# Eight-core adaLN block: SP's x2 stores and residual loads one slot later in the slot schedule

### What does this kernel compute?

```python
# sa, ca, ga, sb, cb, gb: six rows of silu(c) @ wmod; ga, gb with |.| kept >= 0.25
h = _layernorm(x) * (1 + ca) + sa
x = x + ga * attn(h)          # x2: chunks of 12 queries, 24 keys, relative positions, output product @ Wpost.T
h = _layernorm(x) * (1 + cb) + sb
x = x + gb * ffn(h)           # the f32 output
# ffn(x): x_prev = x shifted down by one row, mixed into x:
#   xr = mu_r * x + (1 - mu_r) * x_prev ;  xk likewise
#   out = sigmoid(xr @ W_r.T) * (square(relu(xk @ W_k.T)) @ W_v.T)
```

### What was edited?

The store of a tile is issued two slots behind the slot of its second output product in place of one, and the residual load of the next but one tile three slots behind that product in place of two. No work is added or left out.

```diff
+XST, RLD = 2, 4
...
             for b in range(5):
                 for tl, at in POSTS[b]:
-                    if s == BASE[b] + at + 1:
+                    if s == BASE[b] + at + XST:
                         store_x2(tl)
-                    if s == BASE[b] + at + 3:
+                    if s == BASE[b] + at + RLD:
                         load_res(tl + 2)
```

### Where does the old version spend its time?

The page is one execution under the profiler, slowest core; times in us unless marked ns, Lnnn a source line. Parts: engine busy times, 40 slices in busy tenths (PEclk is TensorE's granted clock), DMA queues, the critical chain, the costliest instruction groups (busy, mean ns, idle before and its releaser), DMA issues.

```text
span 605.4 us, 10085 instructions; the slowest of 8 cores (594.3 to 605.4 us)
## 1 busy us (share of the span) xinstructions
PE 502.1 (83%) x3192; PEld 280.8 (46%) x3192; DVE 376.6 (62%) x654; ACT 247.2 (41%) x522; POOL 69.9 (12%) x102
## 2 busy tenths in 40 slices
PE   1107699986876799998899798799979999999996
PEld 1103256554633455555455455455435454545452
DVE  5875003589352667478965458945498878866263
ACT  2121930223743572345445542354406354544421
POOL 4026000001111111011201120001010101000000
PEclk9999899988889699999999999989999999999999
DMA  8999995898889568194892773445836262402021
GB/s 231 304 313 155 161 163 87 213 307 227 240 154 207 165 190 244 68 276 144 225 300 62 104 209 124 159 142 113 222 70 230 53 209 53 144 21 104 2 106 39
DMA packets 45187, 98.95 MB, mean 163 GB/s; under 512 B 18736, under 2 KB 19376, under 8 KB 45136
## 3 DMA queue, kind: packets, MB, share of 16 engines
q1 hardware_dynamic: 36880, 81.13, 44.7%
q0 software_dynamic: 8256, 17.18, 16.9%
HBM read 89.62 MB, written 17.81 MB: 177 GB/s over the span
## 4 chain that ended last, share of the span: by engine, by line
PE 56%; DVE 14%; DMA 14%; issue 9%; ACT 4%; SPq 1%; DVEq 1%; POOL 1%; ACTq 0%; POOLq 0%
PE PD L339 11%; PE PD L452 7%; PE PAV L452 6%; PE PD L350 5%; PE PD L428 5%; PE PD L440 4%; PE PSC L452 4%; DMA xc<-x_in 3%; PE PAV L440 3%; DMA x2d<-xc 2%; DMA st<-wcol 2%; ACT h L900 2%; DMA wt<-wmod 2%; PE PSC L440 2%; PE PD L419 2%
## 5 line engine op out<-in xcount | busy, mean ns | idle before, releaser
L339 PE MATMUL PD<-h,wt 128*128 128x420 bf16 (+2 forms) x592 | 116.1, 351 | 11.2 <-ACT q L886 5.7
L339 PEld LDWEIGHTS PD<-h,wt 128*128 128x128 bf16 x592 | 57.3, 100 | 58.0 <-issue 18.3
L350 PE MATMUL PD<-wt,h 128*120 128x512 bf16 (+1 forms) x320 | 76.5, 394 | 0.0
L1058 POOL TENSOR_TENSOR mv<-mv,c_nh 128x1 f32<-128x1 f32 (+1 forms) x34 | 33.6, 989 | 327.2 <-DVE mv L570 327.2
L428 PE MATMUL PD<-wt,av 128*128 128x512 bf16 (+1 forms) x264 | 61.9, 385 | 0.0
L669 DVE TENSOR_SCALAR k<-PD 128x420 bf16<-128x420 f32 (+1 forms) x40 | 23.9, 599 | 56.2 <-PE PD L339 56.0
L350 PEld LDWEIGHTS PD<-wt,h 128*120 128x120 bf16 (+1 forms) x320 | 41.9, 136 | 25.9 <-issue 3.5
L911 ACT CAST vt<-PD 120x512 bf16<-120x512 f32 (+1 forms) x40 | 23.5, 589 | 67.9 <-PE PD L350 65.0
L900 ACT ACTIVATE h<-PAV,col_sa,col_ca 128x128 bf16<-128x128 bf16 (+7 forms) x120 | 40.2, 477 | 13.9 <-PE PAV L312 13.7
L708 DVE TENSOR_TENSOR xc<-PD,xc 128x512 f32<-128x512 f32 (+1 forms) x33 | 22.5, 689 | 30.1 <-PE PD L428 28.0
L428 PEld LDWEIGHTS PD<-wt,av 128*128 128x128 bf16 (+1 forms) x264 | 25.4, 99 | 28.6 <-issue 1.5
(11 more groups left out here) (147 smaller groups left out, 852.0 us busy)
## 6 DMA issues: line engine op xcount, KB each, us to landing
st<-wcol SPq DMA_DIRECT2D x24, 512.0 KB, 7.5
xc<-x_in SPq DMA_DIRECT2D x17, 512.0 KB, 5.6
x2d<-xc SPq DMA_DIRECT2D x16, 512.0 KB, 5.6
out<-st SPq DMA_DIRECT2D x16, 512.0 KB, 2.7
xt<-x_in SPq DMA_DIRECT2D x15, 512.0 KB, 10.6
st<-wmod SPq DMA_DIRECT2D x12, 512.0 KB, 6.0
wt<-wcol SPq DMA_DIRECT2D x8, 512.0 KB, 13.9
st<-wpost SPq DMA_DIRECT2D x8, 512.0 KB, 11.3
```

The costliest lines, as they stand in the source:

```text
L339: m = t.matmul(out=ps[:, 0:n], lhsT=w[:, 1024 * ct + 128 * ot:1024 * ct + 128 * ot + 128], rhs=hb[b % 3][:, CW * ct + lo:CW * ct + lo + n] ...
L350: mm = t.matmul(out=ps[0:m, 0:512], lhsT=hb[b % 3][:, CW * ct + g0:CW * ct + g0 + m], rhs=wt[2][:, 1024 * ct + 512 * hf:1024 * ct + 512 * ...
L1058: g.tensor_tensor(out=mv[n % 3][0:r, 3:4], in0=mv[n % 3][0:r, 2:3], in1=cNH[0:r, :], op=ALU.pow).then_inc(g_pow, 1)
```

### What were the times without the change?

| what | value |
|---|---|
| time, median of 3 runs | 603.56 us |
| the profiled execution's own time | 606.99 us |
| its span, slowest core (core 4) | 605.4 us |
| spans of the eight cores | 594.3 to 605.4 us |
| mean granted TensorE clock of core 4 | 0.963 |
| PE busy / DVE busy / ACT busy | 83% / 62% / 41% |
| PE busy in 415 to 460 us | 40.77 of 45 us |
| PE busy in 460 to 606 us | 140.13 of 146 us |

### Faster or slower?

About level: a run takes 0.41% more time than it did.

The changed kernel is slower by 0.41%: ratio 1.0041, 95% interval 1.0026 to 1.0057, which is 2.5 us (1.6 to 3.4) of 603.4. The medians of 20 runs each are 605.83 us and 603.38 us before. Forecast were 606.6 us, between 604.8 and 608.6.

The account below looks back on a forecast made before the run. Over most slots TensorE's own work sets the time; at the end of attention the chain runs through SP's stores and x2 loads, whose delay reaches TensorE whole. 603.6 + 3.0 = 606.6 us, range 604.8 to 608.6.

Parts of the forecast that it names:

- the delay would reach TensorE and the end: End of attention: x2 loads of tiles 6 to 8 start 3.0 us later, and this delay reaches TensorE whole.
- The sizes on SP's path: End of attention: store 13 at about 423.9, residual 15 at 427.6, store 14 at 429.8, landing at 433.5 us.
- Which of the two moved stores counts: End of attention: late store 13 and transpose 5 (1.65 us) ahead of store 14 lie on one path, 3.0 us later.
- The two changes of order around slots 60 to 72: Stores only fall behind staging loads waiting for VectorE; their residuals are wanted several microseconds later; counted as nothing.
- The way to the other side: End of attention: landings of 2 us each, x2 loads move under 1 us; about 603.3 us; faster 6%.

### Why was the prediction right, and which of its terms were not?

The forecast was 3.0 us slower; the kernel is 2.5 us slower (ratio 1.0041, 1.0026 to 1.0057).

**The main cause.** SP has one instruction stream, and at the end of attention the x2 loads of tiles 6 to 8 stand in it behind a residual load that waits for the landing of store 14. With the transposes ahead of the stores, these loads start 14.2 us behind the end of the last attention scores on TensorE, which stands ahead of all that was reordered, in place of 12.2, VectorE's statistics 18.7 in place of 17.2, TensorE waits 5.0 us for VectorE in place of 3.7, and a core ends after 188.5 us in place of 186.8 (means of eight cores; some 0.8 us of the last difference is a stretch at a granted clock of 0.81 on two cores). With only this part of the change the mean span of cores 4 to 7 was 2.9 us above before (1.7 to 4.1). With the last residual load moved behind the x2 loads, so that SP does not wait for the landing of store 14 ahead of them, it was 4.1 us below that (2.1 to 6.2).

**That the delay would reach TensorE and the end.** Right. In eight kernels the time from the addition that TensorE waits for to the end stayed within 153.2 to 154.7 us, while the addition moved by 3.3 (row by row, means of four or eight cores). The forecast took the delay of the loads to arrive whole; 0.4 us of 1.9 was given back, since the loads landed 4.5 us behind their start in place of 4.9.

**The sizes on SP's path.** The sum came near the measured time though most of its terms were off, and that is in part luck. The two transposes were taken to hold SP as long as before, 4.45 us; they took 3.1 us in the mean (2.7 to 4.2 by core), and store 13 started 2.9 us later than before (mean), where 4.7 had been forecast. Its landing was taken as 3.7 us, and residual 15 started 4.1 us behind it (mean). Transpose 5 held SP for 1.24 us, not 1.65. So store 14 started 1.4 us later, not 3.0. Its landing, taken as unchanged at 3.7 us, took 4.3 and gave half a microsecond back to the sum. The x2 loads moved by 1.9 us instead of 3.0 in the traces, less than the 2.5 us (1.6 to 3.4) of the runs.

**Which of the two moved stores counts.** The forecast added both to one path, and had transpose 5, 1.65 us, as the larger piece of the delay of store 14. With store 13 alone put back, so that only transpose 5 stood ahead of its store, the loads started 0.6 us later than before and the ratio was 1.0011 (0.9983 to 1.0038). With store 14 alone put back they still started 1.5 us later, and the mean span of cores 4 to 7 was 2.6 us above before (1.6 to 3.6). Before, store 14 waited for VectorE's addition and store 13 had slack: residual 15 started 2.9 us ahead of store 14. Store 13 is the larger part, and not by itself: its landing holds the residual load of tile 15, and that load then stands right in front of store 14, which it delays and whose landing it lengthens. With that residual load moved away behind the x2 loads, and both stores still behind their transposes, store 14 landed in 3.15 us (mean), the loads started after 12.5 us, and the ratio was 1.0008 (0.9986 to 1.0030). Both ratios have intervals that overlap with the 1.0026 to 1.0057 of the change; it is the start of the loads that tells these kernels from it. How much of this was the wait and how much the shared traffic the run does not split, as it takes away both; the longer landing alone shows with store 14 put back, where on one core it came 0.4 us behind the load and took 5.1 us. The Trainium skill, page "DMA: Bandwidth & Descriptors", section "Queues, rings and completion order", says that the DMAs started by SP share one row of rings and that each DMA engine takes their descriptors in ring order; the trace agrees in that the store's landing grew from 3.15 to between 4.3 and 5.2 us, by kernel, where the residual load was queued just ahead of it. Sharing the same DMA engines' time would show in the same way, and the trace does not tell the two apart.

**The two changes of order around slots 60 to 72.** Nothing was counted for them. Alone they gave a ratio of 0.9988 (0.9940 to 1.0037), but the mean span of cores 4 to 7 was 1.4 us above before (0.5 to 2.3). The kernels with store 13 put back and with residual 15 moved keep this part and lose most of the other. Their ratios are 1.0011 and 1.0008, and the mean spans of their eight cores 1.6 us (0.6 to 2.5) and 0.5 us (0.2 below to 1.3) above before. So its share can hardly be over 2 us and may be nothing. That stays open.

**The way to the other side.** It had stores that land in 2 us, so that the transposes leave the loads within 1 us of their old start. No landing of store 14 was under 2.9 us in the cores measured. The loads did stay within 0.3 us of their old start once residual 15 was out of the way, but not in the changed kernel.

### What carries over to other kernels?

A queue engine that walks a static list meets every wait in it in order: before a store is moved, write down what stands behind it and which load behind that is awaited by a compute engine. Here the loads that mattered stood right behind a small residual load (16 rows) whose buffer wait they did not need, and moving that one load behind them undid the loss with the stores and transposes left as the change has them. When spans of single profiles differ by more than the effect, count from an event just ahead of the change, core by core.

### What did the runs show of the hardware that was not expected?

**How long a DMA transpose holds SP varies, and partly with what was started ahead of it.** The same pair of transposes held SP for 2.6 to 4.5 us: 2.6 to 4.2 with no store right ahead of it and 2.7 to 4.5 behind one, so that for the pair the two cases overlap. The single one took 1.2 us behind a load or behind nothing recent (once, on core 6 of the kernel with residual 15 moved, 2.15 us), 1.5 to 1.7 us right behind a store, and 2.1 to 2.3 us behind a load and a store started within the 1.2 us ahead of it. The Trainium skill, page "DMA: Bandwidth & Descriptors", section "Issuing engines are not separate DMA queues", says that the time a sequencer needs to start a DMA is usually small beside the DMA; for the single transpose, with 1.2 to 2.3 us, it was not small here, since the three transposes took 2.7 to 6.6 us from issue to landing.

**An earlier load is not an earlier landing.** With residual 16 moved behind the x2 loads, the first of these started 0.7 us behind store 14 instead of behind its landing, 2.3 us sooner than before. Its landing took 6.6 us in place of 5.1 (cores 4 to 7), and two thirds of the 2.3 us were gone.

**The clock behind TensorE's wait.** Core 0 of the kernel before, in stretches of 2 us (us, busy time of PE, PEld, DVE, ACT, POOL, granted clock, DMA share, GB/s):

```profile
444.00:446.00 2.00, 0.00 (x0) 0.00 (x0) 2.00 (x5) 0.00 (x0) 0.00 (x0) 1.00 0.00 0
446.00:448.00 2.00, 1.35 (x4) 0.53 (x5) 2.00 (x4) 0.00 (x0) 0.00 (x0) 0.72 0.04 10
448.00:450.00 2.00, 2.00 (x6) 0.73 (x5) 1.90 (x4) 0.00 (x0) 0.00 (x0) 0.50 0.83 289
```

After a wait of 3.7 us the granted clock is 0.50, which is the 1.2 GHz level, and the 16 matmuls that follow take 5.30 us, where they take 3.61 on the core that kept the 2.4 GHz level (core 1 before, core 4 after). The Trainium skill, page "TensorE: Matmul & The Clock Gate", section "Part 1: The HAM clock gate", tells of these two levels and of the fall when the engine idles; this trace agrees. The clock fell on seven cores of eight before, and after on seven of eight, with 5.5 and 5.2 us for these matmuls as the mean of the eight. So this surcharge is no part of the difference between the two kernels: a longer wait costs its length, and the fall of the clock had been paid already. A shorter wait can save it. Of the 48 cores compared in the eight traces, eight kept the 2.4 GHz level through these 16 matmuls, behind waits of 2.0 to 2.9 us (on others it fell behind waits of 2.6 and 2.7 us), and they took 152.4 to 152.6 us from the addition to the end of the core; all others took 153.8 us or more. Two of the four cores with residual 16 moved, and three of the four with slots 60 to 72 alone, are among the eight, which is why these two rows have the shortest time from the addition to the end.
